# The bfloat16 cast of the middle part of queries and keys: on GpSimd between its two subtractions, instead of on ScalarE

## The chip, the cores and the metric

The kernel runs as one program on one core of a Trainium2 chip. The core has a matrix engine (TensorE, PE in the rows), three engines for elementwise work (VectorE or DVE, ScalarE or ACT, GpSimd or POOL), a queue that mainly starts transfers (SyncE, SP) and 16 DMA engines. Each engine takes its instructions in the order in which they were written; between engines, semaphores make one wait for another. The metric is the time of one execution on the device in microseconds (us); less is better. The profile gives times from the first to the last instruction, the span.

## The reference, cut to what matters

The input is x with 16 batches of 512 tokens of 128 features, float32. Four blocks are added to it in turn, each on the normalised x: attention a, a mixture of experts, attention b, and the same mixture again.

```
x = x + attn_a(layernorm(x))     # 16 heads of 8 columns, a bias per head and distance
x = x + ffn(layernorm(x))        # 8 experts, the best 2 per token
x = x + attn_b(layernorm(x))     # the same shape, no bias by distance
x = x + ffn(layernorm(x))

q, k, v = x_norm @ Wq + bq, x_norm @ Wk + bk, x_norm @ Wv + bv
attn    = softmax(scale * q @ k.T (+ bias))      # per batch and head, 512 x 512
out     = (attn @ v) @ Wo + bo
```

The change lies in the two attention blocks.

## The kernel before, in words

`attention_phase` runs twice, with tile names that begin with aa_ for attention a and ab_ for attention b. The batches go through a software pipeline: step s does the exponentials and value products of batch s (stage "B"), the row maxima of the scores of batch s+1 ("A"), the projections of batch s+2 ("front") and the output of batch s-1 ("tail"). Steps run from -2 to 16; `steps` writes out the first and last ones and loops over those between. A step has 16 slots, one per head, and each slot four tiles c of 128 keys. Stages A and B are both active in most steps; front and B are together in steps 0 to 13, fourteen steps.

The order in which each engine works is written out by hand, slot by slot. `SCALAR_SIDE` is a table of what ScalarE does between its exponentials: (slot, tile, what, stage). `REST_SLOTS` and `LAST_PART_SLOTS` say in which slot GpSimd does the two subtractions for queries (0) and keys (1). Nothing is planned at run time.

For each batch the queries and the keys (128 x 512 each, float32, tile `proj`) are split into three bfloat16 parts whose sum keeps nearly the whole float32 value: high = bf16(proj), rest = proj - high, mid = bf16(rest), last = rest - mid. `split_high` (L615) and `split_mid` (L620) are ScalarE's casts, `rests` (L739) and `last_part` (L744) GpSimd's subtractions. The queries' high part belongs to slot 3, tile 2, their middle part to slot 4, tile 1; for the keys it is slots 5 and 6. When the last part is there (semaphore `parts_ready`), SP stores the parts to HBM and loads them again in other layouts (strips for the maxima, stacks for the scores), which are used in later steps.

TensorE computes in each slot four score products into two alternating PSUM tiles (L578; each waits for the exponential two products earlier), four products for the maxima (L560, in tile 0), perhaps a side product (after tile 1), and value products (L546). The value products lag by four slots: in slot 4 they begin with the first group of four heads, and there and in slots 8, 12 and 0 they stand behind the last score product of the slot and wait for the whole group. In aa_ that wait is on `band_done`: GpSimd multiplies the exponentials of each head, near the diagonal, with a table that holds the bias by distance (L768 for three tiles, L770 for the last, at the end of each slot). So the first value products of slot 4 need the band products of slots 0 to 3. In ab_ there is no such table, and the value products wait for ScalarE's exponentials (L673) directly.

The maxima are split in the same way on GpSimd alone, on a 32 x 128 tile (`split_max`, L724 to L731). ScalarE also copies the summed heads out of PSUM at the start of slots 4 and 12 (`keep_heads`, L657).

Of the kernel before, what the change touches and what calls it, by code (L numbers as in the profile page):

```python
# [9 lines left out]
ACT = mybir.ActivationFunctionType  # L10
# [59 lines left out]
def wait(eng, sem, value):  # L70

    if isinstance(value, int) and value <= 0:
        return
    eng.wait_ge(sem, value)
# [18 lines left out]
def wait_apart(eng, sem, value, passed):  # L93

    eng.wait_ge(sem, value)
    eng.sem_inc(passed, 1)
# [77 lines left out]
class Norm:  # L174
# [48 lines left out]


SCALAR_SIDE = [
    (2, 1, "xT", "front"), (3, 1, "q", "front"), (3, 2, "q_high", "front"), (4, 1, "q_mid", "front"),
    (5, 1, "k", "front"), (5, 2, "k_high", "front"), (6, 1, "k_mid", "front"), (9, 1, "v", "A"),
    (10, 1, "outT", "tail"),
]
VECTOR_SIDE = [  # L230
# [2 lines left out]
]  # L233

REST_SLOTS = {3: 0, 5: 1}
LAST_PART_SLOTS = {4: 0, 6: 1}


def active(stage, s):
# [8 lines left out]
def spare_index(what):  # L248

    def count(s):  # L250
        n = spare_before(s)
        for _, name, stage in SPARE_USES:
            n += active(stage, s)
            if name == what:
                return n
    return count


def attention_phase(nc, sems, tag, x_sb, mv_all, rstd, ident, w_dram, rel_bias, load_args=None):
# [4 lines left out]
    with ExitStack() as ctx:  # L264
        def sb(name, shape, dt=F32):
            return ctx.enter_context(nc.sbuf_tensor(tag + name, shape, dt))

        def sem(name):
            return sems.new(tag + name)
# [11 lines left out]
        rest = sb("rest", [P, SEQ])  # L281
        strip_rows = STRIP_ROWS + (TILES if biased else 0)
        parts = [sb("q_parts", [P, PARTS, SEQ], BF16), sb("k_parts", [P, PARTS, SEQ], BF16)]
# [45 lines left out]
        rest_ready = sem("rest_ready")  # L329
        mid_ready = sem("mid_ready")  # L330
# [20 lines left out]
        passed = sem("passed")  # L351
# [8 lines left out]
        def steps(eng, step, unrolled=2, after=None):  # L360

            for s in (-2, -1, 0):
                step(Step(s), s % 2, lambda stage, s=s: active(stage, s))
                if after is not None:
                    after(s)
            with eng.Fori(0, (BATCH - 4) // unrolled) as reg:
                for i in range(unrolled):
                    step(Step(1 + i, unrolled, reg), (1 + i) % 2, lambda stage: True)
            for s in range(BATCH - 3, BATCH + 1):
                step(Step(s), s % 2, lambda stage, s=s: active(stage, s))  # L370

        with nc.Block() as block:
# [235 lines left out]
            @block.scalar  # L608
            def _(act):
                def split_high(st, i):  # L610

                    act.wait_ge(spare_free, st.at(spare_index("qk"[i])))

                    wait(act, parts_stored, st.at(lambda s: 16 * per_store * (s + 2)))
                    nc.scalar.activation(parts[i][:, 0, :], proj[:], ACT.Copy).then_inc(high_ready, 1)  # L615

                def split_mid(st, i):
                    n = lambda s: 2 * (s + 2) + i + 1
                    act.wait_ge(rest_ready, st.at(n))
                    nc.scalar.activation(parts[i][:, 1, :], rest[:], ACT.Copy).then_inc(mid_ready, 1)  # L620

                def spare_read(st, par, what):
                    if what == "xT":
                        act.wait_ge(spare_full, st.at(spare_index(what)))
                        nc.scalar.copy(x_normT[par][:], spare[:]).then_inc(spare_free, 1)
                    elif what == "v":

                        wait(act, pv_done, st.at(lambda s: HEADS * s))
                        act.wait_ge(spare_full, st.at(spare_index(what)))
                        v = v_pairs[1 - par][:].rearrange("p t (h c) -> p (t h) c", c=PAIR_COLS)  # L630
                        nc.scalar.copy(v[:, :, V_COLS:V_COLS + HEAD_DIM],
                                       spare[:].rearrange("p (n d) -> p n d", d=HEAD_DIM)).then_inc(spare_free, 1)
                    elif what in ("q", "k"):
                        i = "qk".index(what)

                        wait(act, rest_ready, st.at(lambda s: 2 * (s + 2) + i))
                        act.wait_ge(spare_full, st.at(spare_index(what)))
                        nc.scalar.activation(proj[:], spare[:], ACT.Identity, bias=qk_bias[:, i:i + 1],
                                             scale=(scale, 1.0)[i]).then_inc(spare_free, 1)
                    elif what == "outT":  # L640
                        act.wait_ge(spare_full, st.at(spare_index(what)))
                        nc.scalar.copy(heads_outT[:], spare[:]).then_inc(spare_free, 1)

                def side(st, par, what):
                    if what[1:] == "_high":
                        split_high(st, "qk".index(what[0]))
                    elif what[1:] == "_mid":
                        split_mid(st, "qk".index(what[0]))
                    else:
                        spare_read(st, par, what)  # L650

                def keep_heads(st, g):

                    act.wait_ge(pv_done, st.at(lambda s: HEADS * (s - g) + half * (g + 1)))

                    wait(act, spare_full, st.at(lambda s: spare_index(f"heads{g}")(s - 1)))
                    nc.scalar.copy(heads_raw[g][:], o_ps[:]).then_inc(heads_kept, 1)  # L657

                def step(st, par, on):
                    for slot in range(SLOTS):  # L660
                        if biased and st.reg is None and st.first == -1 and slot < bias.band_count:
                            bias.keep_band(act, slot)
                        if slot == GROUP and on("tail"):
                            keep_heads(st, 1)
                        if slot == 3 * GROUP and on("B"):
                            keep_heads(st, 0)
                        if on("B"):

                            wait(act, pv_done, st.at(lambda s: HEADS * s + GROUP * (slot // GROUP) - GROUP))
                        for c in range(TILES):  # L670
                            if on("B"):
                                act.wait_ge(b_full, st.at(lambda s: HEADS * TILES * s + TILES * slot + c + 1))
                                nc.scalar.activation(probs[:, slot % (2 * GROUP), c, :], b_ps[:, c % 2, :],  # L673
                                                     ACT.Exp).then_inc(exp_done, 1)
                            for at, tile, what, stage in SCALAR_SIDE:
                                if (at, tile) == (slot, c) and on(stage):
                                    side(st, par, what)

                def after(s):
                    if s == -2:  # L680
                        if biased:
                            bias.load_strip_rows(act, 0)
                        act.wait_ge(filled, 6)
                        if load:
                            norm.on_scalar(act, 1)

                if biased:
                    bias.load(act)
                norm.on_scalar(act)
                if biased:  # L690
                    bias.on_scalar(act)
                act.wait_ge(rows_set, 1)
                steps(act, step, after=after)

            @block.gpsimd
            def _(pool):
# [37 lines left out]
                def rests(st, i):  # L734

                    n = lambda s: 2 * (s + 2) + i + 1
                    wait(pool, parts_ready, st.at(lambda s: 2 * (s + 2) + i))
                    pool.wait_ge(high_ready, st.at(n))
                    nc.gpsimd.tensor_tensor(rest[:], proj[:], parts[i][:, 0, :], ALU.subtract).then_inc(rest_ready, 1)  # L739

                def last_part(st, i):
                    n = lambda s: 2 * (s + 2) + i + 1
                    pool.wait_ge(mid_ready, st.at(n))
                    nc.gpsimd.tensor_tensor(parts[i][:, 2, :], rest[:], parts[i][:, 1, :],  # L744
                                            ALU.subtract).then_inc(parts_ready, 1)

                def step(st, par, on):
                    for slot in range(SLOTS):
# [8 lines left out]
                        if on("front") and slot in REST_SLOTS:  # L757
                            rests(st, REST_SLOTS[slot])
                        if on("front") and slot in LAST_PART_SLOTS:
                            last_part(st, LAST_PART_SLOTS[slot])  # L760
                        if biased and on("B"):
# [948 lines left out]
```

## Time and profile before

| what | value |
|---|---|
| median of 3 runs | 2797.69 us (2797.55 to 2804.42) |
| profiled execution, its own time | 2797.95 us |
| its span | 2795.9 us |
| TensorE busy | 82% |
| VectorE busy | 68% |
| ScalarE busy | 62% |
| GpSimd busy | 49% |
| mean granted clock of TensorE | 0.908 of full speed |

The shares are means over four phases of different kinds; the two attention phases take most of the span. A timeline row has the start, the duration, the engine, the line and the operation with its tiles (out<-in), how many of one kind follow each other, and in brackets how long the engine had no work before and who released it. Where several of a kind are merged, the duration is that of the whole run of them. TensorE's ends are modelled, and the durations of neighbours overlap; differences of starts are safer.

### The profile page before, as it was taken

Reading aid. Unit: us, or ns where it says so; the run is one execution under the profiler, and the core shown is the slowest. Engines: PE = TensorE matmul, PEld = TensorE weight load, DVE = VectorE, ACT = ScalarE, POOL = GpSimd, SP = SyncE. Lnnn points to the kernel's source line nnn. Section 1 sums busy time; section 2 is a strip of 40 time slices with the busy share of each in tenths; the row PEclk is TensorE's granted clock in tenths of the full one; section 3 lists DMA queues with packets and bytes.
Section 4 is the critical chain, followed back from the end, with each engine's and each line's share of the span. In section 5 each row is a group of like instructions: output and inputs, shape, how many; then the busy total and the mean of one; then the engine's idle time right before and its main releaser. Section 6 shows DMA issues by size and latency. Waiting matters only on the chain. (4 is left out here: it accounts for less than half of the span.)

```text
span 2795.9 us, 53409 instructions
## 1 busy us (share of the span) xinstructions
PE 2280.9 (82%) x14892; PEld 1127.5 (40%) x14892; DVE 1892.0 (68%) x3247; ACT 1733.2 (62%) x3948; POOL 1371.6 (49%) x1536
## 2 busy tenths in 40 slices
PE   2798998999999658998507999999999987499990
PEld 0222222222222248998501222222222226399980
DVE  7777778778777264556457788888888845455553
ACT  2577777777777515665303788888788772266650
POOL 3577777777776457662752212122122101767266
PEclk9699999999999858999855999999999996699995
DMA  5843444354353113332323544445435412234233
GB/s 145 237 110 85 102 119 97 87 130 101 79 125 69 55 47 106 103 106 72 88 65 81 137 104 99 126 93 130 108 90 132 98 35 77 75 104 111 79 99 106
DMA packets 325803, 280.37 MB, mean 100 GB/s; under 512 B 47321, under 2 KB 305721, under 8 KB 325689
## 3 DMA queue, kind: packets, MB, share of 16 engines
q1 hardware_dynamic: 308632, 245.47, 35.1%
q0 software_dynamic: 16384, 33.59, 4.0%
q8 instruction: 46, 0.75, 0.1%
q14 instruction: 53, 0.43, 0.1%
q10 hardware_dynamic: 688, 0.13, 0.0%
HBM read 153.20 MB, written 123.95 MB: 99 GB/s over the span
## 5 line engine op out<-in xcount | busy, mean ns | idle before, releaser
L871 DVE TENSOR_REDUCE aa_row_max<-aa_a_ps 128x2 f32<-128x1024 f32 x512 | 601.7, 1219 | 180.5 <-PE aa_a_ps L560 172.8
L871 DVE TENSOR_REDUCE ab_row_max<-ab_a_ps 128x2 f32<-128x1024 f32 x512 | 601.9, 1219 | 157.4 <-PE ab_a_ps L560 151.9
L673 ACT ACTIVATE aa_probs<-aa_b_ps 128x512 f32<-128x512 f32 x1024 | 574.6, 599 | 205.5 <-PE aa_b_ps L578 200.1
L673 ACT ACTIVATE ab_probs<-ab_b_ps 128x512 f32<-128x512 f32 x1024 | 574.8, 599 | 159.9 <-PE ab_b_ps L578 153.2
L1438 ACT ACTIVATE f_hiddenT<-f_up_ps,f_w_now 128x128 f32<-128x128 f32 x1192 | 339.7, 368 | 209.7 <-PE f_down_ps L1400 197.2
L768 POOL TENSOR_TENSOR aa_probs<-aa_probs,aa_band 128x576 f32<-128x576 f32 x256 | 359.6, 1405 | 182.7 <-ACT aa_probs L673 182.6
L578 PE MATMUL aa_b_ps<-aa_q_stack,aa_k_stack 99*128 99x512 bf16 x1024 | 369.1, 395 | 53.9 <-ACT aa_probs L673 32.2
L578 PE MATMUL ab_b_ps<-ab_q_stack,ab_k_stack 99*128 99x512 bf16 x1024 | 366.2, 391 | 54.1 <-ACT ab_probs L673 32.4
L1324 POOL DMA_INDIRECT f_row_space<-results_dram,f_slot_of x256 | 268.1, 1047 | 215.2 <-DMA results_dram<-f_ys 138.4
L1306 POOL DMA_INDIRECT sorted_dram<-f_row_space,f_slot_of x256 | 273.5, 1068 | 147.6 <-issue 77.5
L1390 PE MATMUL f_up_ps<-f_xsT,f_w_now 128*128 128x128 f32 x2384 | 332.0, 284 | 9.5 <-DVE f_w_now L1580 7.3
L1400 PE MATMUL f_down_ps<-f_w_now,f_hiddenT 128*128 128x128 f32 x2384 | 314.5, 275 | 2.4 <-ACT f_hiddenT L1438 2.4
L1390 PEld LDWEIGHTS f_up_ps<-f_xsT,f_w_now 128*128 128x128 f32 x2384 | 300.8, 198 | 21.9 <-issue 13.1
L1580 DVE COPY f_w_now<-f_w 128x1156 f32 x298 | 228.5, 771 | 104.0 <-DVE f_ys L1586 92.2
L546 PE MATMUL aa_o_ps<-aa_probs,aa_v_pairs 128*18 128x512 f32 x2048 | 274.1, 608 | 26.3 <-POOL aa_probs L770 24.7
L1400 PEld LDWEIGHTS f_down_ps<-f_w_now,f_hiddenT 128*128 128x128 f32 x2384 | 289.6, 192 | 3.5 <-ACT f_hiddenT L1438 3.5
L546 PE MATMUL ab_o_ps<-ab_probs,ab_v_pairs 128*18 128x512 f32 x2048 | 270.0, 600 | 0.7 <-ACT ab_probs L673 0.7
L578 PEld LDWEIGHTS aa_b_ps<-aa_q_stack,aa_k_stack 99*128 99x128 bf16 x1024 | 89.7, 97 | 416.5 <-ACT aa_probs L673 319.5
L578 PEld LDWEIGHTS ab_b_ps<-ab_q_stack,ab_k_stack 99*128 99x128 bf16 x1024 | 90.0, 96 | 412.1 <-ACT ab_probs L673 324.0
L1586 DVE TENSOR_TENSOR f_ys<-f_down_ps,f_w_now 128x128 f32<-128x128 f32 x298 | 86.7, 291 | 214.1 <-PE f_down_ps L1400 208.5
L724 POOL CAST ab_max_parts<-ab_max_negated 32x128 bf16<-32x128 f32 x32 | 8.9, 279 | 427.2 <-DVEq L813 381.1
L560 PE MATMUL ab_a_ps<-ab_k_strip,ab_q_strip 24*128 24x512 bf16 x1024 | 132.1, 403 | 32.0 <-DMA ab_k_strip<-ab_k_strip_dram 16.4
(244 smaller groups left out, 2247.3 us busy)
## 6 DMA issues: line engine op xcount, KB each, us to landing
f_xs<-sorted_dram SPq DMA_DIRECT2D x298, 64.0 KB
results_dram<-f_ys SPq DMA_DIRECT2D x298, 64.0 KB
aa_q_parts_dram<-aa_q_parts SPq DMA_DIRECT2D x48, 384.0 KB
aa_k_stack<-aa_k_parts_dram SPq DMA_DIRECT2D x96, 192.0 KB
aa_q_stack<-aa_q_parts_dram SPq DMA_DIRECT2D x96, 192.0 KB
ab_q_parts_dram<-ab_q_parts SPq DMA_DIRECT2D x48, 384.0 KB, 7.1
ab_k_stack<-ab_k_parts_dram SPq DMA_DIRECT2D x96, 192.0 KB
ab_q_stack<-ab_q_parts_dram SPq DMA_DIRECT2D x96, 192.0 KB
```

Source lines behind the costliest of these rows:

```text
L546: last = nc.tensor.matmul(o_ps[32 * j:32 * j + PAIR_COLS, :], v_pairs[which][:, c, first:first + PAIR_COLS], probs[:, h % (2 * GROUP), c, ...
L560: last = nc.tensor.matmul(a_ps[:, j, :], q_strip[1 - par][rows, g, c * P:(c + 1) * P], k_strip[1 - par][rows, g, :], start=True, stop=True)
L578: nc.tensor.matmul(b_ps[:, c % 2, :], k_stack[0:B_ROWS, slot, c * P:(c + 1) * P], q_stack[0:B_ROWS, slot, :], start=True, stop=True).then_ ...
L673: nc.scalar.activation(probs[:, slot % (2 * GROUP), c, :], b_ps[:, c % 2, :], ACT.Exp).then_inc(exp_done, 1)
L768: nc.gpsimd.tensor_tensor(first, first, table, ALU.mult)
L871: nc.vector.reduce_max(by_head[:, GROUP * g + 2 * i:GROUP * g + 2 * i + 2, c], a_ps[:, 2 * i:2 * i + 2, :], AX.X).then_inc(max_taken, 1)
L1306: nc.gpsimd.indirect_dma_start(out=xs_dram[c % 2], in_=x_norm[:, CHUNK_START[c] + t, :], in_offset=None, out_offset=bass.IndirectOffsetOnA ...
L1324: nc.gpsimd.indirect_dma_start(out=result(c, i, t), out_offset=None, in_=ys_dram[c % 2], in_offset=bass.IndirectOffsetOnAxis(ap=slots(c, i ...
L1390: last = nc.tensor.matmul(up_ps[:, parity, span], w_now[:, ring, span], xsT[:, parity, :], start=True, stop=True)
L1400: last = nc.tensor.matmul(down_ps[:, parity, 0:EMBD], hiddenT[:, parity, f * P:(f + 1) * P], w_now[:, ring, first:first + EMBD], start=(f ...
L1438: last = nc.scalar.activation(hiddenT[:, parity, span], up_ps[:, parity, span], ACT.Relu, bias=w_now[:, ring, col:col + 1])
L1580: nc.vector.tensor_copy(w_now[:, ring, :], w_sb[:, bass.ds(e, 1), :].rearrange("p o n -> p (o n)")).then_inc(w_ready, 1)
```

## The change

ScalarE's two casts of the middle part leave `SCALAR_SIDE`, and `split_mid` goes. GpSimd's `last_part` now waits for its own first subtraction (with `wait_apart`, a wait followed by an instruction that only counts), casts the rest to the middle part, waits for that, and subtracts. `LAST_PART_SLOTS` moves from slots 4 and 6 to slots 3 and 5, so that subtraction, cast and subtraction stand in one slot, all of them ahead of that slot's band product.

```
--- before.py
+++ after.py
@@ -223,8 +223,8 @@
 
 
 SCALAR_SIDE = [
-    (2, 1, "xT", "front"), (3, 1, "q", "front"), (3, 2, "q_high", "front"), (4, 1, "q_mid", "front"),
-    (5, 1, "k", "front"), (5, 2, "k_high", "front"), (6, 1, "k_mid", "front"), (9, 1, "v", "A"),
+    (2, 1, "xT", "front"), (3, 1, "q", "front"), (3, 2, "q_high", "front"),
+    (5, 1, "k", "front"), (5, 2, "k_high", "front"), (9, 1, "v", "A"),
     (10, 1, "outT", "tail"),
 ]
 VECTOR_SIDE = [
@@ -233,7 +233,7 @@
 ]
 
 REST_SLOTS = {3: 0, 5: 1}
-LAST_PART_SLOTS = {4: 0, 6: 1}
+LAST_PART_SLOTS = {3: 0, 5: 1}
 
 
 def active(stage, s):
@@ -614,11 +614,6 @@
                     wait(act, parts_stored, st.at(lambda s: 16 * per_store * (s + 2)))
                     nc.scalar.activation(parts[i][:, 0, :], proj[:], ACT.Copy).then_inc(high_ready, 1)
 
-                def split_mid(st, i):
-                    n = lambda s: 2 * (s + 2) + i + 1
-                    act.wait_ge(rest_ready, st.at(n))
-                    nc.scalar.activation(parts[i][:, 1, :], rest[:], ACT.Copy).then_inc(mid_ready, 1)
-
                 def spare_read(st, par, what):
                     if what == "xT":
                         act.wait_ge(spare_full, st.at(spare_index(what)))
@@ -644,8 +639,6 @@
                 def side(st, par, what):
                     if what[1:] == "_high":
                         split_high(st, "qk".index(what[0]))
-                    elif what[1:] == "_mid":
-                        split_mid(st, "qk".index(what[0]))
                     else:
                         spare_read(st, par, what)
 
@@ -740,6 +733,8 @@
 
                 def last_part(st, i):
                     n = lambda s: 2 * (s + 2) + i + 1
+                    wait_apart(pool, rest_ready, st.at(n), passed)
+                    nc.gpsimd.tensor_copy(parts[i][:, 1, :], rest[:]).then_inc(mid_ready, 1)
                     pool.wait_ge(mid_ready, st.at(n))
                     nc.gpsimd.tensor_tensor(parts[i][:, 2, :], rest[:], parts[i][:, 1, :],
                                             ALU.subtract).then_inc(parts_ready, 1)
```

## Rows read from the trace of the kernel before

**Rows 1.** Page of the profile, section 1: busy us, share of the span, instructions.

```profile
PE 2280.9 (82%) x14892; PEld 1127.5 (40%) x14892; DVE 1892.0 (68%) x3247; ACT 1733.2 (62%) x3948; POOL 1371.6 (49%) x1536
```

**Rows 2.** Timeline of TensorE, one aa_ step: start us, us, instruction, [idle before <-releaser].

```profile
436.07 0.88 PE L578 MATMUL aa_b_ps<-aa_q_stack,aa_k_stack 99*128 99x512 bf16 x2 [0.58 <-ACT aa_probs L673]
437.69 1.05 PE L546 MATMUL aa_o_ps<-aa_probs,aa_v_pairs 128*18 128x512 f32 x8 [0.75 <-POOL aa_probs L770]
...
440.73 0.63 PE L546 MATMUL aa_o_ps<-aa_probs,aa_v_pairs 128*18 128x512 f32 x4
...
450.66 0.62 PE L546 MATMUL aa_o_ps<-aa_probs,aa_v_pairs 128*18 128x512 f32 x4 [0.42 <-POOL aa_probs L770]
```

**Rows 3.** Timeline of ScalarE, slot 4 of the same step.

```profile
434.92 0.60 ACT L657 COPY aa_heads_raw<-aa_o_ps 128x512 f32<-128x512 f32 x1
435.39 1.12 ACT L673 ACTIVATE aa_probs<-aa_b_ps 128x512 f32<-128x512 f32 x2
436.35 0.67 ACT L620 ACTIVATE aa_q_parts<-aa_rest 128x512 bf16<-128x512 f32 x1
```

**Rows 4.** Timeline of GpSimd, slots 3 to 9 of the same step.

```profile
434.63 1.15 POOL L739 TENSOR_TENSOR aa_rest<-aa_proj,aa_q_parts 128x512 f32<-128x512 f32 x1 [1.21 <-ACT aa_q_parts L615]
435.75 1.41 POOL L768 TENSOR_TENSOR aa_probs<-aa_probs,aa_band 128x576 f32<-128x576 f32 x1
437.11 0.46 POOL L770 TENSOR_TENSOR aa_probs<-aa_probs,aa_band 128x128 f32<-128x128 f32 x1
437.52 1.17 POOL L744 TENSOR_TENSOR aa_q_parts<-aa_rest,aa_q_parts 128x512 bf16<-128x512 f32 x1
...
442.39 1.16 POOL L739 TENSOR_TENSOR aa_rest<-aa_proj,aa_k_parts 128x512 f32<-128x512 f32 x1 [1.93 <-ACT aa_k_parts L615]
...
448.79 1.40 POOL L768 TENSOR_TENSOR aa_probs<-aa_probs,aa_band 128x576 f32<-128x576 f32 x1 [0.56 <-ACT aa_probs L673]
...
453.65 0.28 POOL L729 CAST aa_max_parts<-aa_max_rest 32x128 bf16<-32x128 f32 x1 [0.17 <-POOL aa_max_rest L726]
454.01 0.42 POOL L731 TENSOR_TENSOR aa_max_parts<-aa_max_rest,aa_max_parts 32x128 bf16<-32x128 f32 x1
```

**Rows 5.** Instructions of line 744, 80 to 960 us: count, duration ns min/median/max, starts.

```profile
L744 POOL TENSOR_TENSOR aa_q_parts<-aa_rest,aa_q_parts x14: 1154/1164/1173, 114.4 to 813.3; 128x512 bf16<-128x512 f32 x14
```

**Rows 6.** Windows behind slot 4: us, busy PE, PEld, DVE, ACT, POOL, PEclk, DMA, GB/s.

```profile
220.20:223.20 3.00, 2.99 (x14) 0.44 (x15) 0.00 (x0) 0.81 (x2) 2.76 (x3) 0.50 0.00 0
...
437.70:440.70 3.00, 3.00 (x17) 0.82 (x17) 1.26 (x2) 1.57 (x4) 2.75 (x3) 1.00 0.00 0
...
813.40:816.40 3.00, 3.00 (x15) 0.99 (x16) 0.62 (x1) 0.99 (x3) 2.83 (x3) 0.62 0.00 0
```

**Rows 7.** Timeline of TensorE, two aa_ steps in which the granted clock falls.

```profile
220.21 1.91 PE L546 MATMUL aa_o_ps<-aa_probs,aa_v_pairs 128*18 128x512 f32 x8 [0.75 <-POOL aa_probs L770]
...
224.76 0.62 PE L546 MATMUL aa_o_ps<-aa_probs,aa_v_pairs 128*18 128x512 f32 x4
...
705.22 1.91 PE L546 MATMUL aa_o_ps<-aa_probs,aa_v_pairs 128*18 128x512 f32 x8 [0.84 <-POOL aa_probs L770]
...
710.82 1.48 PE L546 MATMUL aa_o_ps<-aa_probs,aa_v_pairs 128*18 128x512 f32 x8
```

**Rows 8.** Groups of GpSimd by line and shape: busy us, mean ns | idle before.

```profile
L729 POOL CAST aa_max_parts<-aa_max_rest 32x128 bf16<-32x128 f32 x32 | 8.9, 280 | 5.4 <-POOL aa_max_rest L726 5.4
...
L142 POOL MEMSET zeros<- 128x512 f32 x1 | 0.5, 524 | 0.3 <-POOLq L1699 0.3
...
L143 POOL MEMSET ident<- 128x128 f32 x1 | 0.2, 201 | 0.0
```

**Rows 9.** Timeline of TensorE, slot 4 of an ab_ step.

```profile
1779.02 0.88 PE L578 MATMUL ab_b_ps<-ab_q_stack,ab_k_stack 99*128 99x512 bf16 x2 [0.58 <-ACT ab_probs L673]
```

**Rows 10.** Timeline of ScalarE, the same slot.

```profile
1779.31 0.67 ACT L620 ACTIVATE ab_q_parts<-ab_rest 128x512 bf16<-128x512 f32 x1
```

**Rows 11.** Waits over the span: us in total, times, longest us.

```profile
POOL ab_q_parts L744 <- ACT ab_q_parts L620: 19.6, 16, 1.3
```

More of the change, by code:

```diff
@@ L225 @@
 SCALAR_SIDE = [
-    (2, 1, "xT", "front"), (3, 1, "q", "front"), (3, 2, "q_high", "front"), (4, 1, "q_mid", "front"),
-    (5, 1, "k", "front"), (5, 2, "k_high", "front"), (6, 1, "k_mid", "front"), (9, 1, "v", "A"),
+    (2, 1, "xT", "front"), (3, 1, "q", "front"), (3, 2, "q_high", "front"),
+    (5, 1, "k", "front"), (5, 2, "k_high", "front"), (9, 1, "v", "A"),
     (10, 1, "outT", "tail"),
@@ L235 @@
 REST_SLOTS = {3: 0, 5: 1}
-LAST_PART_SLOTS = {4: 0, 6: 1}
+LAST_PART_SLOTS = {3: 0, 5: 1}
 def active(stage, s):
@@ L615, in split_high @@
                     nc.scalar.activation(parts[i][:, 0, :], proj[:], ACT.Copy).then_inc(high_ready, 1)
[L617 to L620, printed above, removed]
                 def spare_read(st, par, what):
@@ L646, in side @@
                         split_high(st, "qk".index(what[0]))
-                    elif what[1:] == "_mid":
-                        split_mid(st, "qk".index(what[0]))
                     else:
@@ L742, in last_part @@
                     n = lambda s: 2 * (s + 2) + i + 1
+                    wait_apart(pool, rest_ready, st.at(n), passed)
+                    nc.gpsimd.tensor_copy(parts[i][:, 1, :], rest[:]).then_inc(mid_ready, 1)
                     pool.wait_ge(mid_ready, st.at(n))
```

## The prediction

> **What bounds the kernel now.** I read the page's busy shares first: TensorE leads with 82% of the span, GpSimd has 49% [rows 1]. A mean over four phases says nothing about the stage that changes, so I went to the timelines of one step of the first attention phase (tiles aa_), engine beside engine.
>
> TensorE works through the step almost without gaps; what is left are short waits. In slot 4 its second score product starts at 436.07 after 0.58 us without work, and the first value product of the group starts at 437.69 after another 0.75 us, released by GpSimd's band product (L770) [rows 2]. The first value product of the next group of heads, in slot 8, waits 0.42 us for the same line [rows 2]. The exponentials on ScalarE run behind TensorE, not ahead of it. So a microsecond that TensorE loses in slot 4 is a microsecond of the step: the rest of the step follows from it in queue order, and no later idle stretch of TensorE is large enough to give it back.
>
> GpSimd in the same stretch: first subtraction of the queries at 434.63, the band product of slot 3 from 435.75 to 437.11 + 0.46 = 437.57, then the second subtraction (437.52) [rows 4]. TensorE's wait ends 0.12 us after 437.57. This is the point that the change touches: the band product of slot 3 is the last thing before TensorE's value product, and GpSimd reaches it as soon as the subtraction lets it. Fourteen steps of this phase have this pattern (L744 on the queries, 114.4 to 813.3) [rows 5].
>
> The granted clock matters too. In the 3 us behind that value product it is 0.50 in one step (1.2 GHz), 1.00 in another (2.4 GHz), 0.62 in a third [rows 6]. TensorE had worked at full clock up to the two waits. I put such a window behind the value product of all fourteen steps but the first, where the clock is still low from the start of the phase, so 13: 8 fall (the rows give the first and the last of them), 5 stay at 1.00. From one first value product to that of the next slot takes 440.73 - 437.69 = 3.04 us without a fall [rows 2], 224.76 - 220.21 = 4.55 with one, and 710.82 - 705.22 = 5.60 in the worst step [rows 7]. A fall costs 1.51 us, once 2.56; eight of them about 7 x 1.51 + 2.56 = 13.1 us now.
>
> **The change, part by part.** Durations and sum are made against the profiled execution, 2797.95 us (span 2795.9 and 2.05 around it), 0.26 us above the median of 2797.69.
>
> *ScalarE loses two casts per step.* In slot 4 the cast starts at 436.35. TensorE's 0.58 us wait is for the first exponential of slot 4, which starts at 435.39 behind the copy of the heads (434.92): both are ahead of the cast [rows 3]. Behind it, TensorE next stops for GpSimd, not for ScalarE. In the second attention phase (ab_), the wait of 0.58 us ends at 1779.02 [rows 9], before the cast starts at 1779.31 [rows 10], and no band product follows. I count the relief as nothing in both phases; what it could be worth at most is in the third rival.
>
> *GpSimd gains a cast and two short waits, and the second subtraction moves ahead of the band product.* The new order in slot 3 is subtraction, cast, subtraction, band product of slot 3. The nearest chain in the trace is GpSimd's own split of the maxima: 0.17 us idle before a cast that needs the subtraction before it (453.65), and 454.01 - 453.65 - 0.28 = 0.08 us from the cast to the next subtraction [rows 4]. The cast of 128x512 does not occur on GpSimd. The same cast of 32x128 takes 0.280 us; a memset takes 0.524 at 512 columns and 0.201 at 128, so 0.84 ns per column [rows 8]. Four times the columns at that rate: 0.280 + 384 x 0.84 ns = 0.60 us, my value, because a cast and a memset both leave out the second operand. Bounds: 0.28 (nothing grows with the columns) and 1.16 (the two-operand subtraction on the same tile, 442.39) [rows 4].
>
> The second subtraction costs its pitch. The first one, of the same size, starts at 434.63 and the instruction behind it at 435.75, so 1.12 us [rows 4]. The band product of slot 3 thus starts later by 0.17 + 0.60 + 0.08 + 1.12 = 1.97 us, and TensorE's wait grows from 0.75 to 2.72 us. Fourteen steps: 27.6 us.
>
> Queued behind on GpSimd are the band product of slot 4 and the keys' subtraction. The latter waits for ScalarE (1.93 us at 442.39) [rows 4], whose input is delayed by TensorE too, so the queue has caught up there. From it on, keys' part: subtraction, cast, subtraction, bands of slots 5, 6, 7 instead of band 5 between the two subtractions. Only 0.25 + 0.60 = 0.85 us are new before band 7, and band 7 had 0.56 us idle ahead of it (448.79) [rows 4]. The first value product of slot 8, which waits for band 7, is late by another 0.29 us: 14 x 0.29 = 4.1 us.
>
> *The clock.* The stop before the value product grows to 2.72 us; I let all 13 steps fall, at 1.8 us each, nearer to the seven rows at 1.51 than to the one at 2.56 because longer stops should show more of the long kind. 13 x 1.8 - 13.1 = 10.3 us more. Bounds: 13 x 2.56 - 13.1 = +20, and -6.5 if a fall comes earlier and half of it passes while TensorE stands anyway.
>
> *What costs nothing.* In ab_ GpSimd has no band product, and it sat 19.6 / 16 = 1.2 us before each second subtraction waiting for ScalarE's cast [rows 11]; 0.85 us take its place, so the parts are ready a little earlier and the stores that SP issues when they are ready are never later. Cover: GpSimd's idle time; without it, up to 2 x 0.85 us in 14 steps would be at stake. In aa_ the parts are ready earlier after each first subtraction too (no band product between), so SP's queue (stores, strip loads, maxima) is not held up. Steps without exponentials (the first two of each phase) keep a chain of the same length.
>
> Sum: 27.6 + 4.1 + 10.3 = 42.0; 2797.95 + 42.0 = 2840.
>
> **Rivals.**
> 1. *The clock does not fall more often.* 5 of 13 steps hold 1.00 through 0.58 + 0.75 us of waiting [rows 2, 6]; if it depends on something else than the stop, 2797.95 + 31.7 = 2830. Against it: the falls stand exactly behind this stop.
> 2. *The cast runs at the rate of a two-operand instruction.* From 0.42 us at 128 columns to 1.16 at 512 [rows 4] is 1.93 ns per column: 0.28 + 384 x 1.93 ns = 1.02 us. Both terms grow by 14 x 0.42: 2852. For it: the small cast needs 0.280 us where the subtraction of its shape needs 0.42, not half of it; against: memset's 0.84 [rows 8]. The Trainium skill speaks for a price between the two (GPSIMD Engine Reference, section 3.1 on elementwise cycle accounting): it puts the best case of a tight loop on GpSimd at about 1.8 cycles per element, 769 ns for 512 elements. With that price, an estimate by the Trainium skill, both terms would grow by 14 x 0.17 and the time would be about 2845. No run here shows it; the memset row is faster than that rule.
> 3. *Faster: ScalarE sets the pace.* If the exponentials were the chain that ends last, two casts fewer would shorten every step by 2 x 0.54 us (0.67 less 0.13, the overlap of the copy at 434.92 with the exponential behind it) [rows 3], in 28 steps 30 us: 2768. It decides from the point where ScalarE's queue never runs dry, and where TensorE's value product finds the band product done. Against it: TensorE's slot 4 stop ends with L770 and not with ScalarE [rows 2], and ScalarE's exponential that TensorE waited for precedes the cast [rows 3].
> 4. *No change:* TensorE's longer stop is made up within the step, as the waits in slots 4 to 8 shrink behind it. About 2800. Against it: only 0.42 us of wait are left there to shrink [rows 2].
>
> **How the numbers follow.** Forecast (all 13 fall) 0.60, rival 1 0.15, rival 2 0.15, rival 3 0.06, rival 4 0.04. Bounds: at a 0.28 us cast the first term is 14 x 1.65 = 23.1, the second 0 (0.25 + 0.28 is below 0.56), the clock -6.5: 2815. At 1.16 us: 14 x 2.53 + 14 x 0.85 + 20 = 67: 2865. The range is 2815 to 2866 and leaves out rivals 3 and 4. What a measurement can tell from no change is about 0.3%, 8.4 us. Slower 0.90, within 0.04, faster 0.06.
>
> **What would show it.** Right: in aa_ steps the value product of slot 4 waits about 2.7 us for the band product, 14 times, where it waited 0.75; GpSimd shows subtraction, cast of about 0.6 us, subtraction, band in one run; in slot 8 the wait is about 0.7; a granted clock below 1.00 behind every such stop; ab_ steps keep their length. Wrong: a cast above 1.1 or below 0.4 us; ab_ steps that get shorter (rival 3); a clock that holds (rival 1); a longer wait in slot 4 with the step no longer than before (rival 4).

## The result, and the profile of the changed kernel

The changed kernel takes 2871.56 us (median of four runs, 2870.7 to 2875.05); the kernel before, run beside it, 2799.07 (2797.55 to 2804.42). The ratio is 1.0258, with a 95% interval of 1.024 to 1.0276: slower by 2.6%. Forecast were 2840 and a range up to 2866, so the sign was right and the size was missed. The profiled executions differ by 2871.88 - 2797.95 = 73.9 us, where 42.0 were worked out.

First the page, section 1 (columns as in [rows 1]): TensorE is busy 29 us longer with as many matmuls, and its mean granted clock is 0.895 where it was 0.908: a lower clock and no more work; ScalarE has 64 instructions fewer and GpSimd 64 more, which is two casts in each of the 32 batches of the two attention phases.

```profile
PE 2309.9 (80%) x14892; PEld 1127.4 (39%) x14892; DVE 1892.1 (66%) x3247; ACT 1707.8 (60%) x3884; POOL 1412.4 (49%) x1600
```

Where the 73.9 us came is read from two marks, the square roots of the normalisations that follow the two halves of the program, aa_ with its mixture and ab_ with its own. Timeline of ScalarE, the kernel before:

```profile
1435.86 0.26 ACT L189 ACTIVATE ab__root<-ab__var 128x64 f32<-128x64 f32 x1 [2.31 <-DVE ab__var L194]
...
2328.46 0.26 ACT L189 ACTIVATE f__root<-f__var 128x64 f32<-128x64 f32 x1
```

The same rows of the changed kernel:

```profile
1486.48 0.26 ACT L189 ACTIVATE ab__root<-ab__var 128x64 f32<-128x64 f32 x1 [2.31 <-DVE ab__var L194]
...
2403.39 0.26 ACT L189 ACTIVATE f__root<-f__var 128x64 f32<-128x64 f32 x1
```

The first is late by 50.6 us, the second by 74.9. So aa_'s half lost 50.6, ab_ 24.3, and the rest of the run gave 1.0 back. The forecast had 42 for aa_ and nothing for ab_.

**aa_.** Timeline of GpSimd, slot 3, the answer to [rows 4]: subtraction, cast, subtraction, then the band product, which starts 3.12 us after the first subtraction where it started 1.12 after it before.

```profile
454.00 1.15 POOL L732 TENSOR_TENSOR aa_rest<-aa_proj,aa_q_parts 128x512 f32<-128x512 f32 x1 [1.22 <-ACT aa_q_parts L615]
455.31 0.61 POOL L737 CAST aa_q_parts<-aa_rest 128x512 bf16<-128x512 f32 x1 [0.17 <-POOL aa_rest L732]
456.00 1.15 POOL L739 TENSOR_TENSOR aa_q_parts<-aa_rest,aa_q_parts 128x512 bf16<-128x512 f32 x1
457.12 1.39 POOL L763 TENSOR_TENSOR aa_probs<-aa_probs,aa_band 128x576 f32<-128x576 f32 x1
```

Timeline of TensorE in the same step, the answer to [rows 2]: 0.58 us for ScalarE as before, then 2.74 instead of 0.75 for the band product, and 0.70 instead of 0.42 in slot 8.

```profile
455.44 0.88 PE L578 MATMUL aa_b_ps<-aa_q_stack,aa_k_stack 99*128 99x512 bf16 x2 [0.58 <-ACT aa_probs L666]
459.05 1.91 PE L546 MATMUL aa_o_ps<-aa_probs,aa_v_pairs 128*18 128x512 f32 x8 [2.74 <-POOL aa_probs L765]
...
473.72 1.05 PE L546 MATMUL aa_o_ps<-aa_probs,aa_v_pairs 128*18 128x512 f32 x8 [0.70 <-POOL aa_probs L765]
```

Windows behind the stop of slot 4 in this step and in the next, as in [rows 6]: the granted clock is at its lower level, 0.50 (1.2 GHz), after TensorE had worked at 1.00 up to the stop. In all 13 steps that the prediction looked at the clock falls now.

```profile
459.10:462.10 3.00, 3.00 (x14) 0.45 (x15) 0.02 (x1) 0.56 (x1) 1.60 (x2) 0.50 0.00 0
...
516.40:519.40 3.00, 3.00 (x15) 0.74 (x8) 0.51 (x1) 0.60 (x1) 1.00 (x2) 0.50 0.00 0
```

**ab_.** No term of the forecast held this. Waits of ScalarE from 1500 to 2400 us (columns as in [rows 11]): five stops of about 3 us that no semaphore explains. From 1450 to 2330 us the kernel before has no such line.

```profile
ACT ab_probs L666 <- issue: 14.8, 5, 3.3
```

Timelines of ScalarE and of TensorE at the first of the five, and the window behind it:

```profile
1714.95 0.60 ACT L666 ACTIVATE ab_probs<-ab_b_ps 128x512 f32<-128x512 f32 x1 [0.71 <-PE ab_b_ps L578]
1718.84 1.08 ACT L666 ACTIVATE ab_probs<-ab_b_ps 128x512 f32<-128x512 f32 x2 [3.29 <-issue]
```

```profile
1719.49 1.09 PE L578 MATMUL ab_b_ps<-ab_q_stack,ab_k_stack 99*128 99x512 bf16 x2 [3.22 <-ACT ab_probs L666]
```

```profile
1719.50:1725.50 6.00, 6.00 (x25) 0.94 (x25) 1.95 (x2) 3.19 (x6) 1.28 (x4) 0.52 0.60 99
```

ScalarE stands, TensorE waits 3.22 us for its exponential, and the clock is at 0.52 in the 6 us behind that. The other four lie at 1823.65, 1929.09, 2034.58 and 2140.04, so 105.3 us apart on average: two steps, one trip of ScalarE's loop, which has six trips and so goes back to its start five times. TensorE's five waits there add up to 14.4 us, and behind them it works for some 23 us at the lower clock, which at half speed costs about 11, an estimate from windows of 1 us: together about the 24.3 that ab_ lost. Another line of the page differs between the two kernels, the queue that carries instructions (section 3: packets, MB, share). Before:

```profile
q14 instruction: 53, 0.43, 0.1%
```

and in the changed kernel:

```profile
q14 instruction: 77, 0.63, 0.1%
```

The extra packets lie inside the loop. In the view of the DMA queues from 1740 to 2150 us the kernel before has none on this queue, and the changed kernel has 20:

```profile
q14 instruction: 20, 0.16, 0.1%
```

One packet lies in each of the five stops, here from 1820.9 to 1823.7 us:

```profile
q14 instruction: 1, 0.01, 2.1%
```

### The profile page after: what moved, and what is told of

It is laid out like the page before. It is cut to its first block and busy times, and to the rows that moved or that the text cites. A ratio compares the mean times of both kernels' runs of the same rounds, so it can differ in the third digit from the quotient of the medians.

```text
span 2869.8 us, 53461 instructions
## 1 busy us (share of the span) xinstructions
PE 2309.9 (80%) x14892; PEld 1127.4 (39%) x14892; DVE 1892.1 (66%) x3247; ACT 1707.8 (60%) x3884; POOL 1412.4 (49%) x1600
## 5 line engine op out<-in xcount | busy, mean ns | idle before, releaser
L546 PE MATMUL aa_o_ps<-aa_probs,aa_v_pairs 128*18 128x512 f32 x2048 | 285.4, 632 | 56.3 <-POOL aa_probs L765 54.7
```

What stands on the lines that cost most here:

```text
L546: last = nc.tensor.matmul(o_ps[32 * j:32 * j + PAIR_COLS, :], v_pairs[which][:, c, first:first + PAIR_COLS], probs[:, h % (2 * GROUP), c, ...
```

## The experiments

Theory A had two halves. In aa_ the cost is what stands on GpSimd ahead of the band product of slot 3; in ab_ it is where ScalarE's loop now lies in its own code, since the change took instructions out ahead of it. Rival B was that GpSimd's cast, or the work that moved, slows both phases. Ratios are to the kernel before, timed on the same chip beside the run.

| run | what | median, us | ratio (95%) |
|---|---|---|---|
| e1 | changed, ScalarE's ab_ loop 24 instructions further | 2845.0 | 1.0151 (1.0134 to 1.0168) |
| e2 | before, ScalarE's aa_ loop 20 further | 2820.8 | 1.0067 (1.0049 to 1.0085) |
| e9 | as e1, 254 further | 2879.4 | 1.0274 (1.0252 to 1.0295) |
| e3 | as e1, cast and second subtraction behind the band product | 2800.9 | 0.9999 (0.9988 to 1.0010) |
| e5 | as e1, second subtraction behind the band product | 2821.8 | 1.0071 (1.0056 to 1.0087) |
| e6 | as e1, the queries' cast done twice | 2856.8 | 1.0200 (1.0184 to 1.0216) |
| e4 | as e1, the whole chain behind the band product | 2801.3 | 0.9999 (0.9987 to 1.0012) |
| e7 | as e4, the keys' chain spread over three slots | 2781.3 | 0.9930 (0.9916 to 0.9943) |
| e8 | casts on ScalarE, GpSimd's order eased | 2797.6 | 0.9987 (0.9977 to 0.9997) |

### Where ScalarE's loop lies: e1, e2, e9

All three add counting instructions ahead of a loop, which run once; the loops themselves stay as they are. e1, in the changed kernel:

```
+                if not biased:
+                    for _ in range(24):
+                        act.sem_inc(passed, 1)
```

> The changed kernel with 24 increments of a semaphore more in ScalarE's program, ahead of its loop of the second attention phase (ab_) and run once; every loop keeps its instructions and its order. Theory A (the 24 us of ab_ come from where ScalarE's loop now lies in its code: once per trip, five times, it issues nothing for 2.7 to 3.3 us): with the loop moved by 24 instructions those five stops are gone, the ab_ step (second subtraction of the queries to the next one, mean) is back at 48.6 from 50.2, the time is 2871.6 - 24 = about 2847. Rival B (ab_ is slower because of the work itself, GpSimd's cast or the moved subtraction): the step stays at 50.2 and the time at about 2871.

2845.0: 26.5 us less than the changed kernel, or 30 by the two ratios, as the chips differ. The five stops are gone, the instruction queue is back at 52 packets, none of them from 1740 to 2150 us, and the ab_ step (first to last second subtraction of the queries, divided by 15) is (2229.4 - 1500.5) / 15 = 48.59 us. The rows are of the kernel before, of the changed kernel and of e1 (line by line: count, duration ns, first and last start); the first two give 48.61 and 50.19.

```profile
L744 POOL TENSOR_TENSOR ab_q_parts<-ab_rest,ab_q_parts x16: 1152/1161/1163, 1453.2 to 2182.3; 128x512 bf16<-128x512 f32 x16
```

```profile
L739 POOL TENSOR_TENSOR ab_q_parts<-ab_rest,ab_q_parts x16: 1151/1160/1161, 1504.0 to 2256.8; 128x512 bf16<-128x512 f32 x16
```

```profile
L742 POOL TENSOR_TENSOR ab_q_parts<-ab_rest,ab_q_parts x16: 1151/1161/1166, 1500.5 to 2229.4; 128x512 bf16<-128x512 f32 x16
```

e2 takes the kernel before, which has none of the change, and puts instructions ahead of ScalarE's loop in the other attention phase:

```
+                if biased:
+                    for _ in range(20):
+                        act.sem_inc(passed, 1)
```

> The kernel before, its casts still on ScalarE, with 20 increments of a semaphore more in ScalarE's program ahead of its loop of the first attention phase (aa_), run once; nothing else differs. Theory A (position in the code): the loop of aa_ now lies where its trips stop as those of ab_ do in the changed kernel, five or six stops of about 3 us on ScalarE, with TensorE waiting and its granted clock falling behind, 20 to 28 us: about 2820. The loop of ab_ moves by 20 too, and should still run without stops (step 48.6). Rival B (position is nothing): about 2798, and no such stops.

2820.8, as theory A has it. The stops are there (waits of ScalarE), and the queue has the 77 packets of the changed kernel:

```profile
ACT aa_probs L673 <- issue: 15.1, 5, 3.6
```

```profile
q14 instruction: 77, 0.63, 0.1%
```

The first lies at 262.17 us, the last at 710.08, 112 us apart, which is two aa_ steps. The ab_ loop moved by 20 too and still has no such stop. So neither the cast nor its engine is needed for this loss.

e9 asks whether it is the position or just any padding: 254 increments instead of 24.

> e1 with 254 increments on ScalarE ahead of the loop of ab_ where e1 has 24. The Trainium skill (Runtime: NRT & Kernel Launch, instruction fetch mechanics) describes instructions fetched in blocks; an estimate from its sizes gives 256 instructions to a block. Theory A (the stops come from where the loop lies against such blocks): 254 is 2 short of a whole block, so the loop lies as in the changed kernel, the five stops of about 3 us on ScalarE are back and the ab_ step is 50.2 again; the time is 2870 or, as the increments themselves may take some us ahead of the phase, up to 2885. Rival B (any instructions ahead of the loop, or their delay, take the stops away): the step stays at 48.6 and the time is 2845 to 2860.

The stops are back (waits of ScalarE, then the ab_ step, 49.97 us), with 79 packets in the instruction queue:

```profile
ACT ab_probs L666 <- issue: 15.1, 5, 3.9
```

```profile
L742 POOL TENSOR_TENSOR ab_q_parts<-ab_rest,ab_q_parts x16: 1153/1162/1166, 1519.7 to 2269.3; 128x512 bf16<-128x512 f32 x16
```

The time is 2879.4: the stops, and the start of the phase about 16 us later than in the changed kernel (1519.7 against 1504.0), which goes to the 254 increments ahead of it. So it is not the padding as such but the position: with 0 and 254 instructions more the loop stops, with 24 it does not, as a period near 256 would have it. The runs do not measure that period. The Trainium skill (Runtime: NRT & Kernel Launch, instruction fetch mechanics) says that instructions come in blocks of 256, that most engines hold two of them, and that a taken branch to a target outside these two has to fetch before it goes on. These runs agree: 24 to 27 packets more on the instruction queue whenever there are five stops, one stop for each way back to the loop's start, the stops' return at 254 instructions, and one packet of that queue inside each of the 15 stops of the changed kernel, e2 and e9. That ScalarE waits for just this packet is inferred from where it lies. The stops measure 2.3 to 3.9 us each on ScalarE.

### What stands ahead of the band product: e3, e5, e6

Four orders of slot 3 on GpSimd, all with e1's padding, so that ab_ is left alone. e3 puts cast and second subtraction behind the band product; the cast stays on GpSimd:

```
-LAST_PART_SLOTS = {3: 0, 5: 1}
+LAST_PART_SLOTS = {4: 0, 6: 1}
```

> The cast on GpSimd as in the changed kernel, but cast and second subtraction in slots 4 and 6 instead of 3 and 5, so they stand behind the band product of slots 3 and 5 as the second subtraction did before; with the 24 increments of e1. Theory A (in aa_ it is the place ahead of the band product that costs, not the cast on GpSimd): the first value product of slot 4 waits about 0.75 us again, the clock falls as often as before, only the keys' 0.3 us in slot 8 of 14 steps are left, about 4 us: 2802. Rival B (GpSimd's cast as such costs, through its load or a later stall): 2830 or more.

2800.9, the time before. The first value product of slot 4 waits as it did in [rows 2] (timeline of TensorE), and both phases keep their steps: 52.29 us in aa_ (52.26 before) and 48.57 in ab_ (48.61), from these rows.

```profile
436.11 1.26 PE L546 MATMUL aa_o_ps<-aa_probs,aa_v_pairs 128*18 128x512 f32 x8 [0.73 <-POOL aa_probs L768]
```

```profile
L742 POOL TENSOR_TENSOR aa_q_parts<-aa_rest,aa_q_parts x16: 1152/1154/2007, 31.3 to 815.7; 128x512 bf16<-128x512 f32 x16
...
L742 POOL TENSOR_TENSOR ab_q_parts<-ab_rest,ab_q_parts x16: 1151/1160/1167, 1455.0 to 2183.5; 128x512 bf16<-128x512 f32 x16
```

So the cast on GpSimd and ScalarE's relief, taken together, change nothing in either phase. The relief by itself shows in TensorE's waits for ScalarE's exponentials over the run (page, section 5, the groups of the score products): 32.2 us in aa_ and 32.4 in ab_ before, 31.9 and 32.6 in e3. Rival B falls, and so does the third rival of the prediction. All of aa_'s loss is the moved slots.

e5 leaves only the first subtraction and the cast ahead of the band product (the edit is cut to its tables), and e6 does the queries' cast twice there, the second behind a wait for the first:

```
-LAST_PART_SLOTS = {3: 0, 5: 1}
+MID_PART_SLOTS = {3: 0, 5: 1}
+LAST_PART_SLOTS = {4: 0, 6: 1}
```

```
+                    if i == 0:
+                        nc.gpsimd.tensor_copy(parts[i][:, 1, :], rest[:]).then_inc(mid_once, 1)
+                        wait_apart(pool, mid_once, st.at(lambda s: s + 3), passed)
```

> Half of the move: first subtraction and cast ahead of the band product of slots 3 and 5, the second subtraction behind it (slots 4 and 6, as before); with the 24 increments of e1, to be held against e1 (2845) and e3 (2801). The band product of slot 3 is put back by the 0.17 + 0.61 + 0.08 = 0.86 us of the cast alone, against 1.97 in e1. Theory A (each stop costs its own length in 14 steps, and the falls of the clock come with any stop that is longer than that of before): 2801 + 14 x 0.86 = 12 and nearly the whole of the clock's part of e1 (2845 - 2801 - 14 x 1.97 = 16): 2825 to 2829. Rival B (the clock's part grows with the length of the stop): 2801 + (0.86/1.97) x 44 = 2820. Rival C (no fall is added by a stop of 1.6 us): 2813.

> e1 with the queries' cast in slot 3 done twice, the second behind a wait for the first (keys' cast once): 0.17 + 0.61 = 0.78 us more ahead of the band product of slot 3. Theory A (the stop of slot 4 is paid in full in 14 steps and the clock's part is full already, as nearly every step falls in e1): 14 x 0.78 = 11 us above e1: 2856. Rival B (the clock's part still grows): 2862. Rival C (a longer stop is partly made up in the step): under 2852.

Timeline of TensorE, the value product of slot 4, first in e5 and then in e6:

```profile
446.02 1.92 PE L547 MATMUL aa_o_ps<-aa_probs,aa_v_pairs 128*18 128x512 f32 x8 [1.51 <-POOL aa_probs L774]
```

```profile
462.86 1.91 PE L547 MATMUL aa_o_ps<-aa_probs,aa_v_pairs 128*18 128x512 f32 x8 [3.52 <-POOL aa_probs L772]
```

Sized by the ratios on 2800 us, the ladder of stops is 0.73 us (e3), 1.51 (e5), 2.74 (e1), 3.52 (e6), and the times 2800, 2820, 2842, 2856. The rungs cost 20, 22 and 14 us, each known to about 5 by the intervals of the ratios. Fourteen times the difference of the stops explains 11, 17 and 11 of them, and what is left is 9, 5 and 3.

In windows of 1 us the steps whose clock falls are 10 in e3 and 13 in e5, e1 and e6, and the falls of the longer kind (as the worst step of [rows 7]) are 1, 4, 9 and 13 of these. But the longer the stop, the more of a fall passes while TensorE stands anyway. In the 9 us behind the stops of these 13 steps the time at the lower clock (twice what the granted clock lacks to 1.00) adds up to 37, 56, 61 and 60 us. At half speed that would cost 9, 3 and 0 us more from rung to rung, an estimate. So the clock explains what is left of the first rung, where every step has come to fall, and most of the second; the last rung costs little more than its own length, and its 3 us are within the noise. Of e5's forecasts rival B came nearest, though its time also fits falls in every step that are mostly short; of e6's, theory A.

### A better order: e4, e7, e8

e4 calls the whole chain (both subtractions and the cast) behind the band product of its slot and no longer ahead of it:

```
-                        if on("front") and slot in REST_SLOTS:
-                            rests(st, REST_SLOTS[slot])
-                        if on("front") and slot in LAST_PART_SLOTS:
-                            last_part(st, LAST_PART_SLOTS[slot])
                         if biased and on("B"):
...
                             nc.gpsimd.tensor_tensor(final, final, band[:, slot, 0:P],
                                                     ALU.mult).then_inc(band_done, 1)
+                        if on("front") and slot in REST_SLOTS:
+                            rests(st, REST_SLOTS[slot])
+                        if on("front") and slot in LAST_PART_SLOTS:
+                            last_part(st, LAST_PART_SLOTS[slot])
```

> The changed kernel with the whole chain of a part (first subtraction, cast, second subtraction) behind the band product of its slot and not ahead of it, and the 24 increments of e1. Theory A (what stands on GpSimd ahead of the band product of slot 3 is what TensorE waits for, and the clock falls behind that wait): the wait of slot 4 shrinks from 0.75 to about 0.1 us, the falls go (13 us less by my count in the kernel before), the keys' chain ahead of bands 6 and 7 costs up to 1 us in slot 8 of 14 steps: about 2785, faster than the kernel before. Rival B (TensorE would next wait for something else in slot 4, such as ScalarE's exponential, and the falls stay): 2795 to 2805.

2801.3: a miss for theory A. The stop of slot 4 did shrink (0.25 us at most for the band product), but the keys' chain of 3 us now stood between the band products of slots 5 and 6, and the stop came back in slot 8, with 5 of the 9 falls of these 13 steps behind it (timeline of TensorE):

```profile
450.18 1.47 PE L546 MATMUL aa_o_ps<-aa_probs,aa_v_pairs 128*18 128x512 f32 x8 [1.20 <-POOL aa_probs L764]
```

The other 4 falls stand behind slot 4, where TensorE still waits for ScalarE's exponentials, 0.20 and 0.58 us in one step. So rival B's reason has a share.

e7 spreads the keys' three instructions over slots 5, 6 and 7, each behind its band product (the edit is cut to its tables):

```
-LAST_PART_SLOTS = {3: 0, 5: 1}
+MID_PART_SLOTS = {3: 0, 6: 1}
+LAST_PART_SLOTS = {3: 0, 7: 1}
```

> e4 with the keys' chain spread out: first subtraction behind the band product of slot 5, cast behind that of slot 6, second subtraction behind that of slot 7; the queries' chain stays behind the band product of slot 3. In e4 the band product of slot 7 was the last of three in a row behind 3 us of the keys' chain, and the first value product of slot 8 waited 1.20 us for it. Theory A (that wait is what e4 gave back): only first subtraction and cast, 1.9 us of it, stay ahead of band 7, the wait of slot 8 is gone, 14 x 1.2 = 17 us, and the falls that came behind it too: 2780 to 2788, faster than both kernels. Rival B (what is left of slot 4, 0.20 + 0.58 us for ScalarE's exponentials and 0.24 for the band product, still lets the clock fall in each step): 2788 to 2796. Rival C (the later keys hold up the strips of the next step): 2800 or more.

2781.3, as theory A has it, and faster than both kernels: 0.993 of the time before (0.9916 to 0.9943). The wait of slot 8 is down to 0.43, the clock falls in one of the 13 steps, and the aa_ step is (794.2 - 31.3) / 15 = 50.86 us.

```profile
440.00 1.05 PE L547 MATMUL aa_o_ps<-aa_probs,aa_v_pairs 128*18 128x512 f32 x8 [0.43 <-POOL aa_probs L768]
```

```profile
L746 POOL TENSOR_TENSOR aa_q_parts<-aa_rest,aa_q_parts x16: 1152/1153/2008, 31.3 to 794.2; 128x512 bf16<-128x512 f32 x16
```

Is the cast on GpSimd needed for that, or only the order? e8 starts from the kernel before and keeps both casts on ScalarE, but at the end of slots 4 and 6; GpSimd's subtractions stand behind the band products of their slots (tables only):

```
-    (2, 1, "xT", "front"), (3, 1, "q", "front"), (3, 2, "q_high", "front"), (4, 1, "q_mid", "front"),
-    (5, 1, "k", "front"), (5, 2, "k_high", "front"), (6, 1, "k_mid", "front"), (9, 1, "v", "A"),
+    (2, 1, "xT", "front"), (3, 1, "q", "front"), (3, 2, "q_high", "front"), (4, 3, "q_mid", "front"),
+    (5, 1, "k", "front"), (5, 2, "k_high", "front"), (6, 3, "k_mid", "front"), (9, 1, "v", "A"),
-LAST_PART_SLOTS = {4: 0, 6: 1}
+LAST_PART_SLOTS = {4: 0, 7: 1}
```

> The kernel before with both casts still on ScalarE, and only the order eased as in e7: GpSimd's first subtraction behind the band product of slots 3 and 5, ScalarE's casts at the end of slots 4 and 6 (behind the slot's last exponential), GpSimd's second subtraction behind the band products of slots 4 and 7. Theory A (e7's gain comes from what no longer stands ahead of the band products, not from the engine of the cast): about 2781 as e7. Rival B (the cast on GpSimd has a share, as ScalarE is relieved of 2 x 0.54 us per step): 2790 to 2802.

2797.6, rival B. The band products let TensorE through (0.42 us in slot 8), no fall of the clock is left in the 13 steps, and the aa_ step is down to (804.7 - 29.4) / 15 = 51.69 us, so the order alone gives part of e7's gain there. But ScalarE's casts now hold back exponentials: TensorE waits 0.73 us for one in this row (its timeline), its waits for them between 100 and 925 us grow from 28.1 to 40.2, and the ab_ step grows to (2182.5 - 1445.4) / 15 = 49.14 us, which takes that gain back.

```profile
441.60 0.39 PE L578 MATMUL aa_b_ps<-aa_q_stack,aa_k_stack 99*128 99x512 bf16 x1 [0.73 <-ACT aa_probs L673]
```

So a cast on ScalarE costs time in this place, where in its old one it cost no more than e3's cast on GpSimd; on GpSimd it could stand where e7 puts it. That no order with ScalarE's casts reaches 2781 is not shown: only this one was run.

## Why the prediction missed

**Right: the cost of the chain.** The cast of 128x512 was put at 0.60 us and takes 0.61, with 0.17 us ahead of it as forecast. The group of the keys' casts over aa_ (columns as in [rows 8]):

```profile
L737 POOL CAST aa_k_parts<-aa_rest 128x512 bf16<-128x512 f32 x16 | 9.7, 609 | 2.7 <-POOL aa_rest L732 2.7
```

The Trainium skill's 769 ns for 512 elements (GPSIMD Engine Reference, section 3.1), which the second rival weighed, does not hold for this cast; the memset in [rows 8] was the better guide.

**Right: where it is paid.** The wait of slot 4 grew from 0.73 to 0.97 us in the fourteen steps before to 2.60 to 2.84 after, summed 11.2 and 38.8: 27.6 us, the first term. The second was 4.1 us and is 2.4: the waits of the value products for GpSimd grew by 50.9 - 20.9 = 30.0 in all, and in slot 8 the waits lie between 0.42 and 0.78, and only some of the steps show the 0.70. The two rows are the waits of TensorE before (100 to 870 us) and after (100 to 920).

```profile
PE aa_o_ps L546 <- POOL aa_probs L770: 20.9, 42, 1.0
```

```profile
PE aa_o_ps L546 <- POOL aa_probs L765: 50.9, 42, 2.8
```

**Mis-sized: the clock, 10.3 us forecast and about 20 measured.** That all 13 steps fall was right. The price of a fall was not: "1.8 us each, nearer to the seven rows at 1.51 than to the one at 2.56". It can be had from the length of a step, between the transpositions of x_norm (timeline of TensorE). Before, (804.42 - 103.19) / 13 = 53.94 us, and 52.8 in the mean of the five steps without a fall. Rows of before:

```profile
103.19 1.06 PE L481 MATMUL aa_spare<-ident,aa_x_norm 128*128 128x128 f32 x4
...
804.42 0.60 PE L481 MATMUL aa_spare<-ident,aa_x_norm 128*128 128x128 f32 x4
```

After, (847.77 - 102.61) / 13 = 57.32:

```profile
102.61 0.63 PE L481 MATMUL aa_spare<-ident,aa_x_norm 128*128 128x128 f32 x2
...
847.77 0.49 PE L481 MATMUL aa_spare<-ident,aa_x_norm 128*128 128x128 f32 x3
```

Of these 57.32, the waits took 2.0 + 0.17 more, so the fall has 57.32 - 52.8 - 2.2 = 2.3 to 2.4 us, near its upper bound of 2.56, as 10 of the 13 are of the longer kind (1 of 8 before). That makes 13 x (57.32 - 53.94 - 2.17) = 16 us more. The rest of the 50.6 (50.6 - 30.0 - 16 = some 5) lies in the last step with a split, in the phase's tail, where one more fall stands at 998 us, and in the mixture; it is not split further.

**Failed: the relief of ScalarE.** "I count the relief as nothing in both phases", and with it "ab_ steps keep their length". As work, the relief is nothing, as e3 shows. But taking instructions out of ScalarE's program also moves its later loops, and the ab_ loop came to lie where each way back to its start stops it: five stops, 24.3 us. No term and no rival of the prediction held it, and the range, which summed the bounds of the operations, gave nothing to the code around them. It is the larger of the two misses: e1, the same change without it, takes 2845.0, which lies 5 us above the forecast and well inside the range. Either miss alone would have stayed inside it, as 2840 + 24 is 2864; with the clock's 10 us the time came out beyond 2866.

The four rivals all fell: the clock did not hold, the cast was not slow, ScalarE did not set the pace, and the stop was not made up within the step.

## What to carry to other kernels

What the edit put ahead of the instruction that another engine waits for cost its full pitch in every step, and a lower clock behind it; the same work behind that instruction was free here (e3). That held for GpSimd's band product; in e8 ScalarE's casts held back exponentials too. So look first for the place, then for the engine, and spread a chain over several gaps rather than closing one gap to open another (e4 against e7). An edit that changes the number of an engine's instructions moves the loops behind it: look in the waits of that engine for stops put down to "issue" once per trip, and for a count of instruction packets that rose, before the edit itself is blamed.

## What the runs showed of the hardware

- A loop of ScalarE can stop for 2.3 to 3.9 us each time it goes back to its start, by its place in the program alone. It came with 20 instructions more in one kernel and left with 24 more in another; at 254 it was back. Five such stops were worth 18 us of 2800 in e2, and 26 (30 by the ratios) between the changed kernel and e1.
- The cost of a stop of TensorE is not its length alone. From 0.73 to 1.51 us of stop the time grew by 20 us for 11 us of stops: the granted clock falls to 0.50 in or behind such stops, and did so in 13 of 13 steps instead of 10. From 2.74 to 3.52 us it grew by 14 for 11, no more than the noise above the stops' own length, and the time at the lower clock behind them stayed at some 60 us.
- GpSimd casts 128x512 from float32 to bfloat16 in 0.61 us, about half of what its two-operand subtraction takes on the same tile (1.15). ScalarE took 0.67 for it in [rows 3].
